# x and the angles on ScalarE's queue, the first group ahead of the style network, GpSimd's tables behind two scatters

**Profiler page.** The page is one execution under the profiler, slowest core; times in us unless marked ns, Lnnn a source line. Parts: engine busy times, 40 slices in busy tenths (PEclk is TensorE's granted clock), DMA queues, the critical chain, the costliest instruction groups (busy, mean ns, idle before and its releaser), DMA issues.

```text
span 594.7 us, 17512 instructions
## 1 busy us (share of the span) xinstructions
PE 445.8 (75%) x5377; PEld 321.8 (54%) x5378; DVE 415.5 (70%) x1156; ACT 261.7 (44%) x459; POOL 325.8 (55%) x385
## 2 busy tenths in 40 slices
PE   0323322344999999999998327999999999999980
PEld 0212222232676767776766214676777777677760
DVE  0478888777666666666665067999889999947564
ACT  0442121300333333333333105667687778886750
POOL 3577776774778962400000688868778665333331
PEclk9999999999999999999999657999999999999996
DMA  6499777732455333111110111111000100000011
GB/s 157 84 268 161 142 143 138 142 94 72 106 130 120 77 79 75 53 53 53 53 53 27 45 40 33 34 27 32 17 24 22 42 16 21 3 20 20 3 35 35
DMA packets 119192, 40.93 MB, mean 69 GB/s; under 512 B 86703, under 2 KB 113187, under 8 KB 119139
## 3 DMA queue, kind: packets, MB, share of 16 engines
q1 hardware_dynamic: 113906, 29.43, 22.5%
q0 software_dynamic: 5232, 10.77, 6.4%
HBM read 27.90 MB, written 12.27 MB: 68 GB/s over the span
## 4 chain that ended last, share of the span: by engine, by line
PE 66%; DVE 13%; issue 6%; POOL 5%; ACT 3%; SPq 2%; DMA 1%; DVEq 1%; POOLq 0%; ACTq 0%
PE W L1460 12%; PE W L1469 11%; PE PS L1452 5%; PE W L1570 5%; PE W L1579 5%; PE W L1529 5%; PE W L1548 4%; PE PS L1382 3%; PE W L1538 3%; PE W L1493 2%; PE PS L1518 2%; POOL expert_in_rows L555 2%; PE PS L1446 2%; DVE xn L933 2%; SPq L384 2%
## 5 line engine op out<-in xcount | busy, mean ns | idle before, releaser
L765 ACT ACTIVATE hid<-hid 128x512 f32<-128x512 f32 x71 | 44.8, 630 | 91.2 <-DVE hid L1141 91.2
L1460 PE MATMUL W<-EXP,hid 128*128 x568 | 78.3, 281 | 1.5 <-ACT hid L765 1.0
L555 POOL DMA_INDIRECT expert_in_rows<-ROOM,pos_g x64 | 63.8, 997 | 24.3 <-issue 18.8
L1469 PE MATMUL W<-EXP,ROOM 128*128 x142 | 75.4, 614 | 1.3 <-issue 1.3
L1460 PEld LDWEIGHTS W<-EXP,hid 128*128 128x128 f32 x568 | 68.9, 191 | 9.0 <-issue 8.9
L1141 DVE TENSOR_TENSOR hid<-PS,B1E 128x512 f32<-128x512 f32 x71 | 49.1, 691 | 24.7 <-issue 15.9
L1135 DVE COPY hid<-W 128x512 f32<-128x512 f32 x71 | 49.0, 691 | 17.8 <-PE W L1469 15.6
L622 POOL TENSOR_TENSOR EXP<-EXP,mx 128x512 f32<-128x512 f32 x32 | 33.7, 1052 | 30.9 <-DVE mx L1216 30.5
L581 POOL TENSOR_TENSOR BIAS<-BIAS,ot x32 | 39.4, 1269 | 16.5 <-DMA BIAS<-fside_Bx16xSxS_dram 16.5
L591 POOL COPY EXP<-vm 128x64 f32<-128x64 f32 x2 | 0.4, 230 | 82.4 <-PE W L1460 82.4
L1452 PE MATMUL PS<-ident_rw,hid 128*128 128x128 f32 x284 | 43.5, 276 | 0.1
(11 more groups left out here) (282 smaller groups left out, 1037.6 us busy)
## 6 DMA issues: line engine op xcount, KB each, us to landing
BIAS<-fside_Bx16xSxS_dram SPq DMA_DIRECT2D x128, 64.0 KB
ROOM<-expert_in_rows SPq DMA_DIRECT2D x71, 64.0 KB, 1.8
expert_out_rows<-ROOM SPq DMA_DIRECT2D x71, 64.0 KB
EXP<-L_cond_exp_w_dram SPq DMA_DIRECT2D x1, 2048.0 KB, 9.5
out_dram<-ot SPq DMA_DIRECT2D x8, 256.0 KB, 2.3
expert_in_rows<-ROOM,pos_g POOLq DMA_INDIRECT x64
w<-L_cond_W_dram SPq DMA_DIRECT2D x2, 256.0 KB
B2E<-L_cond_exp_b_dram SPq DMA_DIRECT2D x1, 512.0 KB, 8.1
```

Source lines behind the costliest of these rows:

```text
L555: pool.indirect_dma_start(out=hrows[:, :], out_offset=bass.IndirectOffsetOnAxis(ap=pos_g[:, c, k, t:t + 1], axis=0), in_=hrow[:, c, t, 0:D ...
L765: act.activation(hd, hd, ACT.Relu).then_inc(e_relu.sem, 1)
L1460: ins = pe.matmul(W[2 + c][:, 0:P], hid[:, 0, 2 + c, k * P:(k + 1) * P], W2E[:, bass.ds(last_expert, 1), k, :].rearrange("p o d -> p (o d) ...
L1469: pe.matmul(W[c][:, :], tile_inT[:, c, :], W1E[:, bass.ds(first_expert, 1), :].rearrange("p o f -> p (o f)"), start=True, stop=True).then_ ...
```

**Old kernel.**

| what | value |
|---|---|
| time, median of 3 runs | 596.73 us (596.25 to 597.32) |
| the profiled execution | 596.48 us, span 594.7 us |
| busy: TensorE, VectorE, ScalarE, GpSimd | 75%, 70%, 44%, 55% of the span |
| SyncE issues x | at 4.34 us, for 0.80 us |
| the transfer issue behind it (`hb`, first column) | 5.19 us, for 5.65 us |
| last load that the style network waits for | issued 13.52 us, landed 2.39 us later |
| GpSimd's setup (`P_SET`) ends; the angles' first step | 7.69 us; 19.13 us |
| last scatter | starts 136.78 us, takes 1.12 us |
| first load of the expert loop | issued 139.38 us |

**Reference program.**

```python
mu = x.mean(-1, keepdims=True); var = x.var(-1, keepdims=True)
h = (x - mu) * rsqrt(var + 1e-05) * ln_g + ln_b
m_t = h.mean(1, keepdims=True); v_t = h.var(1, keepdims=True)
h_norm = (h - m_t) * rsqrt(v_t + 1e-08)
se = subj_emb[subject_ids]
hyp = relu(se @ hyp_w1 + hyp_b1) @ hyp_w2 + hyp_b2
sty = relu(hyp @ sty_w1 + sty_b1) @ sty_w2 + sty_b2
gamma, beta = jnp.split(sty, 2, axis=-1)
gamma = softplus(gamma) + 1e-08
h = h_norm * gamma[:, None, :] + beta[:, None, :]
probs = softmax(h_flat @ router_w); gates, idx = top_k(probs, 2)
...
y = einsum('ned,ne->nd', eout, combine)   # 8 experts, 128 -> 512 -> 128
return x + y
```

**Change tried.** x's first four tiles, the seven angle loads and the other 28 tiles of x are issued by ScalarE, on semaphores of their own. The style bias is loaded as two columns. VectorE measures group 0 first and normalises it before the style network's first copy; TensorE transposes it behind the network's first matmul; ScalarE's share of group 0 is woven into the network's steps. GpSimd's tables, from `ld_rest` to `P_TAB`, stand behind the scatters of groups 0 and 1 and ahead of its loop.

```diff
@@ -350,21 +350,16 @@
         def _(sp):
 
             first = (
-                (ids[0:NS, :], on_all(a["itok_B_6_14"], NS)), (embw[:, :], a["L0_cond_subj_emb"]),
+                (embw[:, :], a["L0_cond_subj_emb"]),
                 (hypw1[:, :], a["L0_cond_hyp_w1"]), (hypw2[:, :], a["L0_cond_hyp_w2"]),
                 (styw1[:, :], a["L0_cond_sty_w1"]), (styw2[:, :], a["L0_cond_sty_w2"]),
                 (hb[:, 0:1], col(a["L0_cond_hyp_b1"])), (hb[:, 1:2], col(a["L0_cond_hyp_b2"])),
                 (hb[0:SQ, 2:3], col(a["L0_cond_sty_b1"])),
-                (hb[:, 3:5], a["L0_cond_sty_b2"].rearrange("(c p) -> p c", p=P)),
+                (hb[:, 3:4], col(a["L0_cond_sty_b2"][0:P])), (hb[:, 4:5], col(a["L0_cond_sty_b2"][P:2 * P])),
                 (ln_gb[:, 0:1], col(a["L0_cond_ln_g"])), (ln_gb[:, 1:2], col(a["L0_cond_ln_b"])),
                 (rw[:, :], a["L0_cond_router_w"]),
             )
             rest = (
-                (ids2[:, :], on_all(a["itok_B_34_63"])), (fq[:, :], a["freqs"][:, 0:1]), (ph[:, :], a["freqs"][:, 1:3]),
-                (ang[:, 0, :], a["condB_theta"].rearrange("(t b) -> b t", b=BT)),
-                (ang[:, 1, :], a["condB_phi"].rearrange("(t b) -> b t", b=BT)),
-                (ids3[:, :], on_all(a["itok_B_0_15"], NX + 2)),
-                (dom4[:, :], a["itok_B_0_15"].rearrange("(t b) -> b t", b=BT)),
                 (wada[:, :], a["L2_cond_W_ada"]), (bada[:, :], a["L2_cond_b_ada"].rearrange("(c p) -> p c", p=P)),
                 (doww[:, :], a["L3_cond_down_W"]), (upw[:, :], a["L3_cond_up_W"]),
                 (exw[:, :, :], a["L3_cond_expert_W"].rearrange("e o a -> o e a")),
@@ -380,12 +375,11 @@
                 (rows[:, 2, :], on_all(a["L3_cond_ln_gamma"])), (rows[:, 3, :], on_all(a["L3_cond_ln_beta"])),
             ) + tuple((cols[A * r:A * r + A, 5:6], col(a["L3_cond_down_b"])) for r in range(4))
             assert (len(first), len(rest)) == (N_FIRST, N_REST), (len(first), len(rest))
-            for k, (dst, src) in enumerate(first):
+            sp.dma_start(ids[0:NS, :], on_all(a["itok_B_6_14"], NS)).then_inc(ld_ids, 16)
+            for dst, src in first:
                 sp.dma_start(dst, src, allow_slow_non_contiguous=True).then_inc(ld_first, 16)
-                if k == 5:
-                    sp.dma_start(X[:, :, :], x_view).then_inc(ld_x, 16)
-            for k, (dst, src) in enumerate(rest):
-                sp.dma_start(dst, src, allow_slow_non_contiguous=True).then_inc(ld_angles if k < N_ANGLES else ld_rest, 16)
+            for dst, src in rest:
+                sp.dma_start(dst, src, allow_slow_non_contiguous=True).then_inc(ld_rest, 16)
             sp.dma_start(W1E[:, :, :], a["L0_cond_exp_w1"].rearrange("e d f -> d e f")).then_inc(ld_exp, 16)
             sp.dma_start(W2E[:, :, :, :], a["L0_cond_exp_w2"].rearrange("e (c p) d -> p e c d", p=P)).then_inc(ld_exp, 16)
             for dst, src in ((B1E[:, :, :], a["L0_cond_exp_b1"].rearrange("e (c p) -> p e c", p=P)),
@@ -522,7 +516,19 @@
                 step(pool.tensor_scalar(tr[:, k, :], tr[:, k, :], -PI, None, ALU.max))
             assert n[0] == P_ANG, n[0]
 
-            pool.wait_ge(ld_rest, 16 * (N_REST - N_ANGLES))
+            def scatter(g, c):
+
+                hold(pool, a_row, g)
+                hold_apart(pool, idx_ready, g)
+                for t in range(GT):
+                    for k in range(2):
+                        pool.indirect_dma_start(out=hrows[:, :], out_offset=bass.IndirectOffsetOnAxis(ap=pos_g[:, c, k, t:t + 1], axis=0),
+                                                in_=hrow[:, c, t, 0:D], in_offset=None).then_inc(scattered[c], 16)
+
+            for c in range(2):
+                scatter(c, c)
+
+            pool.wait_ge(ld_rest, 16 * N_REST)
             step(pool.tensor_tensor(hm4[:, :], hm16[:, 0:HP], hm16[:, HP:2 * HP], ALU.add))
             for j in range(2, HJ):
                 step(pool.tensor_tensor(hm4[:, :], hm4[:, :], hm16[:, j * HP:(j + 1) * HP], ALU.add))
@@ -546,17 +552,6 @@
             step(pool.tensor_copy(acf[:, :], acol[:, :]))
             assert n[0] == P_TAB, n[0]
 
-            def scatter(g, c):
-
-                hold(pool, a_row, g)
-                hold_apart(pool, idx_ready, g)
-                for t in range(GT):
-                    for k in range(2):
-                        pool.indirect_dma_start(out=hrows[:, :], out_offset=bass.IndirectOffsetOnAxis(ap=pos_g[:, c, k, t:t + 1], axis=0),
-                                                in_=hrow[:, c, t, 0:D], in_offset=None).then_inc(scattered[c], 16)
-
-            for c in range(2):
-                scatter(c, c)
             with pool.Fori(0, (NG - 2) // 2) as i:
                 for c in range(2):
                     pool.wait_ge(scattered[c], (i + 1) * (16 * 2 * GT))
@@ -684,9 +679,20 @@
                 n[0] += 1
                 ins.then_inc(act_set, 1)
 
+            act.dma_start(X[:, 0:GT, :], x_view[:, 0:GT, :]).then_inc(ld_x0, 16)
+            angles = (
+                (ids2[:, :], on_all(a["itok_B_34_63"])), (fq[:, :], a["freqs"][:, 0:1]), (ph[:, :], a["freqs"][:, 1:3]),
+                (ang[:, 0, :], a["condB_theta"].rearrange("(t b) -> b t", b=BT)),
+                (ang[:, 1, :], a["condB_phi"].rearrange("(t b) -> b t", b=BT)),
+                (ids3[:, :], on_all(a["itok_B_0_15"], NX + 2)),
+                (dom4[:, :], a["itok_B_0_15"].rearrange("(t b) -> b t", b=BT)),
+            )
+            assert len(angles) == N_ANGLES
+            for dst, src in angles:
+                act.dma_start(dst, src, allow_slow_non_contiguous=True).then_inc(ld_angles, 16)
+            act.dma_start(X[:, GT:NT, :], x_view[:, GT:NT, :]).then_inc(ld_x, 16)
             for sig in (a_row, e_in, e_relu):
                 sig.open(act)
-            act.wait_ge(ld_first, 16 * N_FIRST)
             def deviation(g):
 
                 hold(act, a_st, g)
@@ -712,27 +718,28 @@
                 act.activation(hrow[:, c, :, :].rearrange("p (b t) n -> p b t n", b=2), rows_lg[:, :, :, :], ACT.Copy).then_inc(a_row.sem, 1)
 
 
+            deviation(0)
+            act.wait_ge(ld_first, 16 * N_FIRST)
             act.wait_ge(pe_set, E_HYP1)
             step(act.activation(gammaT[:, :], W[0][:, 0:B], ACT.Relu, bias=hb[:, 0:1]))
-            deviation(0)
+            affine(0, 0)
             act.wait_ge(pe_set, E_HYP2)
             step(act.activation(betaT[:, :], W[1][:, 0:B], ACT.Identity, bias=hb[:, 1:2]))
             act.wait_ge(pe_set, E_STY1)
             step(act.activation(idf[0:SQ, :], W[0][0:SQ, 0:B], ACT.Relu, bias=hb[0:SQ, 2:3]))
+            squares(0, 0)
             act.wait_ge(pe_set, E_STY2)
             step(act.activation(betaT[:, :], W[2][:, 0:B], ACT.Identity, bias=hb[:, 4:5]))
             step(act.activation(gammaT[:, :], W[1][:, 0:B], ACT.Identity, bias=hb[:, 3:4]))
             act.wait_ge(act_set, 5)
             step(act.activation(sD[:, :], gammaT[:, :], ACT.Abs))
-            affine(0, 0)
-            squares(0, 0)
+            deviation(1)
+            deviation_over_time(0)
             act.wait_ge(act_set, 6)
             step(act.activation(sD[:, :], sD[:, :], ACT.Exp, scale=-1.0))
             act.wait_ge(act_set, 7)
             step(act.activation(sD[:, :], sD[:, :], ACT.Ln, bias=1.0))
             assert n[0] == A_SET, n[0]
-            deviation(1)
-            deviation_over_time(0)
             affine(1, 1)
             with act.Fori(0, (NG - 2) // 2) as i:
                 for c in range(2):
@@ -906,18 +913,6 @@
                 sig.open(dve)
             for done in tile_st:
                 dve.sem_inc(done, 16)
-            dve.wait_ge(ld_first, 16 * N_FIRST)
-            dve.wait_ge(pool_set, P_SET)
-            step(dve.tensor_copy(dsf[:, :], desc[:, :]))
-            step(dve.tensor_copy(seq[:, :], seqi[:, :]))
-            step(dve.tensor_copy(regf[:, :], regi[:, :]))
-            step(dve.tensor_copy(base[:, :], regi[:, :]))
-            step(dve.tensor_copy(idf[0:NS, :], ids[0:NS, :]))
-            step(dve.tensor_scalar(onehot[:, :], idf[0:NS, :], iof[0:NS, :], None, ALU.is_equal))
-            assert n[0] == D_ONEHOT, n[0]
-
-            dve.wait_ge(pe_set, E_SE)
-            step(dve.tensor_copy(sD[0:SE, :], W[3][0:SE, 0:B]))
             def stats(src, sig, g, st=st, mv=mv, ve=ve):
 
                 for s in range(GT):
@@ -935,7 +930,6 @@
             def tile_of(g, s):
                 return X[:, bass.ds(g * GT + s, 1), :].rearrange("p o d -> p (o d)")
 
-            dve.wait_ge(ld_x, 16)
             def measured(g):
 
                 stats(lambda s: tile_of(g, s), a_st, g)
@@ -1012,9 +1006,23 @@
                 dve.sem_inc(passed["DVE"])
                 dve.tensor_copy(pos_g[:, c, :, :], posf[:, :, bass.ds(g * GT, GT)]).then_inc(idx_ready.sem, 1)
 
+            dve.wait_ge(ld_x0, 16)
             measured(0)
+            dve.wait_ge(ld_ids, 16)
+            dve.wait_ge(pool_set, P_SET)
```

(35 more changed lines are left out.)

**After the run.** The edit cost 1.6% of the run time.

The changed kernel takes 605.71 us (median of 4 runs, 605.59 to 606.89) against 596.49 us of the kernel before: ratio 1.0157, interval 1.0139 to 1.0174, so 9.2 us slower. The profiled execution took 605.59 us, its span is 603.8 us against 594.7.

A forecast was written before the change was run, and what follows sets the result against it. The prediction took the serial chain of row copies, about 11.7 us a group, to set the pace; copy 2 comes 5 us later although everything before it was 11 us earlier: 596.7 + 5.1 = 601.8 us, range 598.5 to 605.5.

The forecast's parts named there:

- a serial chain of copies sets the pace and has no slack to give anything back: First quarter: row copy, choice, transposes, next copy take about 11.7 us a group; a 5 us delay shifts everything behind it.
- copy 2 needs a signal that now stands behind the tables: ScalarE's third row copy needs GpSimd's free-slot signal, given only in its loop; start about 68.4 us instead of 63.30.
- from the group's positions 0.9 us to the first scatter, 10.1 for eight, 9.6 for the tables: GpSimd, group 1: positions at 47.7 us, then start, eight scatters and tables, so copy 2 can start at about 68.4.
- the style matmul starts at 10.7 us instead of 17.45: Kernel start: first small loads no longer queue behind x, so the style matmul was estimated at 10.7 us, not 17.45.
- 4.5 us less from there to the first copy: Style matmul to copy 0: statistics, Sqrt table load and transposes leave the style chain, about 4.5 us less.
- The way to the other side: Slot returned once scatter 0 lands; tables delay only scatter group 2, GpSimd catches up; near 590 us, faster given 0.09.

**Why the direction was right and the size was not.**

The main cause: GpSimd's tables (8.7 us) were put between the scatters of the first two groups and the loop in which GpSimd returns a row slot. ScalarE's copy of the third group (copy 2, counted from 0) waits for that signal, and it stood 15.9 us for it. With the tables' move alone the kernel went from 596.6 to 612.0 us; with the tables alone put back in the changed kernel it went from 605.7 to 590.6. The rest of the change is worth 6.0 us of gain, the tables' place costs 15 us, and 605.7 is what remains. The forecast was 601.8 us (598.5 to 605.5).

The 15 us are more than the 8.7 us of the tables. Before, the signal was given at 63.0 us, while eight scatters of the second group, which ran until about 71, stood ahead of it in the same stream; with the tables' move alone it came at 78.5, behind those scatters and the tables. Giving the slots back ahead of the tables, with these left where they are, saved only half (598.2 us). The tables then still delay the third group's scatters, and the fifth group's copy (copy 4) waits 7.1 us for the slot that these free; 1.8 us of the other half is a wait on GpSimd that this edit itself brought.

- Step "a serial chain of copies sets the pace and has no slack to give anything back": right. Copy 2 was 9.35 us later than before, copy 7 9.2 us, the span 9.1 and the time 9.2 us.
- Step "copy 2 needs a signal that now stands behind the tables": right. ScalarE's longest wait between 40 and 90 us after the change, 15.9 us, names the line of that signal, and it was first given at 72.5 us instead of 63.0. Given ahead of the tables, with these left where they are, it brought the kernel to 598.2 us.
- Step "from the group's positions 0.9 us to the first scatter, 10.1 for eight, 9.6 for the tables": 0.8, 10.06 and 8.7 measured. The tables were 0.9 us over-sized.
- Step "the style matmul starts at 10.7 us instead of 17.45": this one failed, and it is the mis-sized term. It started at 16.61. The forecast had the small loads free once they no longer stood behind x in one queue, and put nothing for x moving beside them on another. 10.7 us has room for a landing like that in the trace of before, 2.4 us after issue; the last small load was issued at 8.06 us and took 8.5 us, because 28 tiles of x, issued at 5.25 us on the other queue, were in flight until 16.1. With 24 of these tiles issued only when the small loads had landed, the last one landed in 1.8 us and the matmul started at 9.68.
- Step "4.5 us less from there to the first copy": 5.0 measured (22.2 us before, 39.62 - 17.45, and 17.1 after, 33.74 - 16.61). Statistics of group 0 and ScalarE's 1.28 us table load ahead of its square root no longer stand in the style chain (the load ran at 21.11 us before and at 6.36 after); no run separates the parts of this step.
- So the first two groups came 5.9 us earlier and not 11, nor in the forecast's 8 to 12. In the sum: 5.1 forecast, plus 5.1 for the missing head start, less 0.9 for the shorter tables and 0.1 for the start of the scatters, is 9.2, as measured. The changed kernel with only the bulk of x delayed had copy 2 2.5 us later than before and took 600.0 us, inside the forecast's range.
- The way to the other side (the slot given back in time, the tables only delaying GpSimd, near 590 us) did not happen; and with the slots given back ahead of the tables it gave 598.2, not 590, since copy 4 then waits 7.1 us for the slot of group 2. Catching up was over-rated: 1.6 us a group does not help a copy that comes before it.

The Trainium skill, DMA: Bandwidth & Descriptors, section Issuing engines are not separate DMA queues, says that transfers started by different engines share the same 16 DMA engines and that several issuers save only issue time. The traces agree: the router load was issued 5.5 us earlier and landed 0.7 us later. The same page, section Queues, rings and completion order, has each DMA engine take turns between its queues by packet; by that a small load is slowed by the bulk and not stopped. The trace agrees: two loads of 0.5 KB issued at 6.88 and 7.36 took 8.0 us each and landed at 14.9 and 15.4, ahead of the bulk (16.1), and from 7 to 13 us both queues moved packets (packets, MB, share of 16 engines; q1 is SyncE's queue with the small loads, q10 ScalarE's with x):

```profile
q10 hardware_dynamic: 724, 1.48, 81.3%
q1 hardware_dynamic: 329, 0.00, 3.4%
```

With 24 tiles of x issued late and the tables put back, the small loads' queue moved 1,438 packets in the same 6 us.

**What to carry to other kernels.**

When work moves inside one engine's stream, list what that stream hands to others further down (signals, freed slots), not only what it computes: 8.7 us of tables cost 15 us because a semaphore that had been raised ahead of eight queued scatters now came behind them and the tables. A second queue frees the issuing engine, not the transfer engines, so issue a bulk load after the small ones that somebody waits for; here that was worth 4.2 us with the tables put back and 5.7 us with the tables left behind the scatters. And a part of a change that hides another's gain is found by undoing it alone: the same edits without the tables' move, and with x's bulk late, take 586.5 us instead of 605.7.

**What the runs showed of the hardware.**

- A 4 KB load landed in 2.4 us when the 2 MB load of x ahead of it was nearly through, in 1.8 us when 24 tiles of x were not yet issued, and in 8.2 to 8.6 us beside 1.75 MB (28 tiles) in flight on another queue.
- GpSimd's sequencer raised a semaphore at 63.0 us while the engine was at the second (begun at 62.55) of eight scatters that stood ahead of it. Behind the tables, whose steps each wait for themselves, it did not run ahead: the last step ended at 72.33 and the semaphore came at 72.5.
- The same 22 table steps took 8.7, 9.5, 10.3 and 9.7 us. Busy time in exactly these stretches (columns: us; then busy us and instructions of TensorE, its weight loads, VectorE, ScalarE and GpSimd; TensorE's clock; DMA share; GB/s), for the kernels after and before, for the changed one with the tables put back and for the changed one with the slots given back ahead of the tables:

```profile
63.63:72.33 8.70, 0.00 (x0) 0.00 (x0) 0.00 (x0) 0.00 (x0) 7.11 (x22) 1.00 0.69 113
```

```profile
40.30:49.82 9.52, 2.26 (x11) 1.56 (x12) 7.89 (x31) 1.20 (x3) 7.93 (x22) 1.00 1.03 204
```

```profile
27.96:38.24 10.28, 3.60 (x17) 2.81 (x17) 8.87 (x35) 4.80 (x6) 8.69 (x22) 1.00 1.02 335
```

```profile
65.05:74.74 9.69, 2.83 (x15) 2.38 (x15) 8.26 (x32) 1.68 (x4) 8.10 (x22) 1.00 0.68 107
```

VectorE is busy for 0, 7.9, 8.9 and 8.3 us of them. The transfers are not the cause of the whole difference: the first and the last stretch have the same DMA share (0.69 and 0.68), and the last is 1.0 us longer. This agrees with the Trainium skill, GPSIMD Engine Reference, section Key points, by which GpSimd shares its on-chip memory interfaces with VectorE and contends with VectorE instructions of certain forms. Which of VectorE's instructions do it, and whether TensorE and ScalarE, also busy in that stretch, have a part, was not tried apart.
